# Expert feed-forward in 24 written-out blocks of two sizes, in one program block with the routing

**Trace summary.** The page is one execution under the profiler, slowest core; times in us unless marked ns, Lnnn a source line. Parts: engine busy times, 40 slices in busy tenths (PEclk is TensorE's granted clock), DMA queues, the critical chain, the costliest instruction groups (busy, mean ns, idle before and its releaser), DMA issues. The chain is left out here.

```text
span 1469.9 us, 23670 instructions
## 1 busy us (share of the span) xinstructions
PE 1208.4 (82%) x7855; PEld 940.4 (64%) x7855; DVE 1093.8 (74%) x1835; ACT 913.1 (62%) x1118; POOL 518.4 (35%) x559
## 2 busy tenths in 40 slices
PE   6999995399999990859999994399964299999991
PEld 5999994399999990524334331233323199999991
DVE  6478776688988985336769888367787588889884
ACT  3555554166666652399999943699741166666661
POOL 3432110335445524013322442035531334554444
PEclk9999998599999995879999997699985599999996
DMA  6222201567777844123333230277821457777755
GB/s 149 40 45 43 44 1 58 172 200 251 248 232 241 248 129 157 43 86 143 143 143 143 117 140 0 86 252 263 292 79 58 166 184 231 236 256 250 232 167 178
DMA packets 114600, 225.82 MB, mean 154 GB/s; under 512 B 15192, under 2 KB 86256, under 8 KB 106096
## 3 DMA queue, kind: packets, MB, share of 16 engines
q1 hardware_dynamic: 102672, 191.79, 38.4%
q0 software_dynamic: 11136, 32.52, 8.2%
q10 hardware_dynamic: 736, 0.80, 0.2%
HBM read 179.40 MB, written 54.07 MB: 159 GB/s over the span
## 5 line engine op out<-in xcount | busy, mean ns | idle before, releaser
L1122 ACT ACTIVATE hid_x<-ps_hx,b_sb 128x256 f32<-128x256 f32 x368 | 154.2, 472 | 177.3 <-PE ps_hx L984 177.3
L1497 POOL COPY near<-xn 128x64 f32<-128x64 f32 (+1 forms) x128 | 121.6, 959 | 289.5 <-PE ps_att_enc L1527 169.1
L982 PE MATMUL ps_yx<-w_hi_x,hid_hi_x 128*128 128x256 f32 x736 | 207.8, 282 | 0.0
L982 PE MATMUL ps_hx<-rows_hi_x,w_hi_x 128*128 128x256 f32 x736 | 205.2, 279 | 2.8 <-DVE rows_lo_x L1147 2.8
L984 PE MATMUL ps_hx<-rows_hi_x,w_lo_x 128*128 128x256 f32 x736 | 204.8, 278 | 0.0
L983 PE MATMUL ps_hx<-rows_lo_x,w_hi_x 128*128 128x256 f32 x736 | 204.6, 278 | 0.0
L983 PE MATMUL ps_yx<-w_lo_x,hid_hi_x 128*128 128x256 f32 x736 | 204.1, 277 | 0.0
L984 PE MATMUL ps_yx<-w_hi_x,hid_lo_x 128*128 128x256 f32 x736 | 203.9, 277 | 0.0
L1597 DVE TENSOR_TENSOR edge<-edge,adjT 128x2048 f32<-128x2048 f32 x64 | 147.2, 2319 | 56.0 <-ACT edge L1465 55.9
L1459 ACT ACTIVATE edge<-f,f_half 128x2048 f32 x96 | 185.9, 1987 | 0.0
L1465 ACT ACTIVATE edge<-edge 128x4096 f32<-128x4096 f32 x48 | 172.5, 3602 | 0.0
(11 more groups left out here) (284 smaller groups left out, 2753.6 us busy)
## 6 DMA issues: line engine op xcount, KB each, us to landing
kept_dram<-x SPq DMA_DIRECT2D x32, 1024.0 KB, 3.9
x<-kept_dram SPq DMA_DIRECT2D x32, 1024.0 KB, 4.9
xn<-in_L_ffn_w SPq DMA_DIRECT2D x23, 1024.0 KB, 5.7
xnT<-in_L_ffn_w SPq DMA_DIRECT2D x23, 1024.0 KB, 7.1
xn<-in_L_ffn_W SPq DMA_DIRECT2D x23, 1024.0 KB, 5.6
xnT<-in_L_ffn_W SPq DMA_DIRECT2D x23, 1024.0 KB, 7.2
adj_b<-in_adj POOLq DMA_DIRECT2D x16, 512.0 KB, 5.1
got_c<-results SPq DMA_DIRECT2D x16, 512.0 KB, 7.7
```

The source lines that it names most:

```text
L982: nc.tensor.matmul(out, w_hi, x_hi, start=start, stop=False)
L1122: nc.scalar.activation(hid[:, m, :], ps_h[:, m, :], ACT.Relu, bias=b1_sb[:, u, m:m + 1]).then_inc(hid_full, 1)
L1497: nc.gpsimd.tensor_copy(g.near[:, j % g.NEAR, 0:DH], k.xn[:, j, ds((hp * 2 + q) * DH, DH)]).then_inc(near_ready, 1)
```

**Old kernel.**

- median of 3 runs: 1472.09 us (1465.75 to 1473.38)
- profiled execution, its own time: 1471.67 us
- its span: 1469.9 us
- PE busy: 1208.4 us (82%)
- DVE busy: 1093.8 us (74%)
- ACT busy: 913.1 us (62%)
- POOL busy: 518.4 us (35%)
- DMA: 225.82 MB, mean 154 GB/s; highest slice 292 GB/s

**Reference program.**

```python
gate_probs = jax.nn.softmax(x @ gate_w + gate_b, axis=-1)     # 8 experts
top_v, top_i = jax.lax.top_k(gate_probs, 2)
...
for e in range(8):
    ce = jnp.sum(jnp.where(top_i == e, top_w, 0.0), axis=-1)
    h = jax.nn.relu(x @ w1[e] + b1[e])                         # 256 -> 1024
    ye = h @ w2[e] + b2[e]                                     # 1024 -> 256
    out = out + ce[..., None] * ye
```

**Change tried.** Slots are laid out in up to 39 tiles instead of 46: each expert's pairs of full or begun tiles go to 15 blocks of two tiles, its odd tile to one of 9 blocks of one tile. Blocks 0 to 17 alternate (single, pair), 18 to 23 are pairs. A block of one tile does its first product as a plain fp32 product straight from the loaded w1, with no high and low part of w1 or of the rows; its second product stays split in three. Each of the 24 blocks still loads one w1 and one w2. Routing and experts are one program block with no barrier between them, all 24 blocks are written out (no hardware loop, no copies of token and row numbers), the biases have semaphores of their own, and the routing has more small steps on tables 39 instead of 46 wide.

```diff
-NB = (TOP * N + E * (BLK - 1)) // BLK
-ST = NB * BT
+ST = (TOP * N + E * (P - 1)) // P
+PAIR_BLOCKS = (ST - E) // BT
+SINGLE_BLOCKS = ST - BT * PAIR_BLOCKS
+BLOCKS = PAIR_BLOCKS + SINGLE_BLOCKS
...
+    pair = [b % 2 == 1 or b >= 2 * SINGLE_BLOCKS for b in range(BLOCKS)]
...
+                def hidden(b):
...
+                        for c in range(KC):
+                            if pair[b]:
+                                ins = split_products(nc, ps_h[:, m, :], (w1_hi[:, c, part], w1_lo[:, c, part]),
+                                                     (rows_hi[:, u, c, :], rows_lo[:, u, c, :]), c == 0, c == KC - 1)
+                            else:
+                                ins = t.matmul(ps_h[:, m, 0:P], w1_sb[:, u, c, part], rows_full[:, c, :], start=(c == 0), stop=(c == KC - 1))
...
+                high_w2(0, 0)
+                turned_rows(0)
+                high_w1(1)
+                for b in range(BLOCKS):
+                    cols = tiles[b] * P
+                    act.wait_ge(b1_in[b % 2], 16 * (b // 2 + 1))
+                    for m in range(FT):
+                        if m % 2 == 0:
+                            act.wait_ge(hid_ps, b * QUADS + m // 2 + 1)
...
+                        s.activation(hid[:, m, 0:cols], ps_h[:, m, 0:cols], ACT.Relu, bias=b1_sb[:, b % 2, m:m + 1]).then_inc(hid_full, 1)
+                        if m == 3:
+                            high_w2(b, 1)
+                    if b + 1 < BLOCKS:
+                        turned_rows(b + 1)
+                        if pair[b] and next_pair[b] is not None:
+                            high_w1(next_pair[b])
+                        high_w2(b + 1, 0)
...
+                pool.wait_ge(xn_out, 64)
+                pool.wait_ge(tokens_ready, 1)
+                gather(0)
+                gather(1)
+                pool.wait_ge(tokens_ready, 2)
+                for b in range(BLOCKS):
+                    if b + 2 < BLOCKS:
+                        pool.wait_ge(turned, b + 1)
+                        gather(b + 2)
+                    pool.wait_ge(y_sb, tiles_to[b + 1])
...
+                def load_w1(b):
+                    u, a = b % 2, b - 2
+                    expert_of[b] = e = sp.value_load(k.expert[0:1, place_of[b]:place_of[b] + 1], min_val=0, max_val=E - 1)
+                    if a >= 0 and pair[a]:
+                        sp.wait_ge(w1_split, 2 * pairs_to[a] + 2)
+                    elif a >= 0:
+                        sp.wait_ge(hid_ps, (a + 1) * QUADS)
+                    sp.dma_start(w1_sb[:, u], w_first[ds(e, 1)].rearrange("o (c p) f -> p (o c) f", p=P)).then_inc(w1_in[u], 16)
...
+                for b in range(BLOCKS):
+                    load_w1(b)
+                    if b < 2:
+                        load_b1(b)
+                        load_w2(b)
+                    else:
+                        load_w2(b)
+                        load_b1(b)
+                    if b:
+                        load_b2(b - 1)
```

More of the change, by code:

```diff
@@ L734, in load_expert @@
[L734 to L749, removed]
@@ L752, in phase_route, with phase_moe @@
-def phase_route(k, layer, w):
-    nc = k.nc
-    name = f"r{layer}"
-    NX = 4
+def phase_moe(k, layer, I, c, cctx):
+    nc = k.nc
+    name = f"m{layer}"
+    NX = 4
+    HC = FT // 2
+    QUADS = FT // 2
+    w_first, w_second, w_b2 = ((I["L0_ffn_w1"], I["L0_ffn_w2"], I["L0_ffn_b2"]) if layer == 0 else
+                               (I["L1_ffn_W1"], I["L1_ffn_W2"], I["L1_ffn_b2"]))
+    pair = [b % 2 == 1 or b >= 2 * SINGLE_BLOCKS for b in range(BLOCKS)]
+    tiles = [BT if p else 1 for p in pair]
+    pairs_to = [sum(pair[:b]) for b in range(BLOCKS + 1)]
+    tiles_to = [sum(tiles[:b]) for b in range(BLOCKS + 1)]
+    place_of = [pairs_to[b] if pair[b] else PAIR_BLOCKS + b - pairs_to[b] for b in range(BLOCKS)]
+    tile0 = [BT * pairs_to[b] if pair[b] else BT * PAIR_BLOCKS + b - pairs_to[b] for b in range(BLOCKS)]
+    same_to = [sum(tiles[b % 2:b:2]) for b in range(BLOCKS + 2)]
+    next_pair = [next((a for a in range(b + 1, BLOCKS) if pair[a]), None) for b in range(BLOCKS)]
+    last_pair = [max([a for a in range(b) if pair[a]], default=None) for b in range(BLOCKS)]
+    last_single = [max([a for a in range(b) if not pair[a]], default=None) for b in range(BLOCKS)]
@@ L769, in phase_route @@
[L769 to L776, removed]
@@ L785, in phase_route, with rsb @@
-        ps_xn = ctx.enter_context(nc.psum_tensor("ps_xn_" + name, [P, NX, 512], F32))
+        with ExitStack() as route_ctx:
+            def rsb(nm, shape, dt=F32):
+                return route_ctx.enter_context(nc.sbuf_tensor(f"{nm}_{name}", shape, dt))
+            logit_rows = rsb("logit_rows", [P, 512])
+            logit, prob = rsb("logit", [P, NT, E]), rsb("prob", [P, NT, E])
+            total_p, ratio = rsb("total_p", [P, NT]), rsb("ratio", [P, NT])
+            top, top_i = rsb("top", [P, NT, E]), rsb("top_i", [P, NT, E], U32)
+            pick = rsb("pick", [P, NT, TOP])
+            hot = rsb("hot", [P, TOP, NT, E], BF16)
+            both = rsb("both", [P, NT + 1, E], BF16)
+            over, counts = rsb("over", [P, E, 2 * E]), rsb("counts", [P, E, 2])
+            before, begins = rsb("before2", [P, 2, E, E]), rsb("begins", [P, 2, E])
+            paired, pairs_end, singles_at, shift = rsb("paired", [P, E]), rsb("pairs_end", [P, E]), rsb("singles_at", [P, 1]), rsb("shift", [P, E])
+            late, base, slot_e = rsb("late", [P, NT, E]), rsb("base", [P, NT, E]), rsb("slot_e", [P, TOP, NT, E])
+            slot_f, tile_m, place = rsb("slot_f", [P, TOP, NT]), rsb("tile_m", [P, TOP, NT]), rsb("place", [P, TOP, NT])
+            tile_b = rsb("tile_b", [P, TOP, NT], BF16)
+            at_tile = rsb("at_tile", [P, TOP, NT, ST], BF16)
+            tile_id, tile_i = rsb("tile_id", [P, TOP, NT, ST], BF16), rsb("tile_i", [P, TOP * NT * ST], I32)
+            tile_hot = rsb("tile_hot", [P, TOP, NT, 2, ST], BF16)
+            lane_hot = rsb("lane_hot", [P, TOP, NT, P], BF16)
+            holder, token_f, wrap, empty = (rsb(s, [P, ST]) for s in ("holder", "token_f", "wrap", "empty"))
+            ends, begun = rsb("ends", [P, 2, E]), rsb("begun", [P, 1])
+            passed, single, past = rsb("passed", [P, BLOCKS, E]), rsb("single", [P, SINGLE_BLOCKS, E]), rsb("past", [P, SINGLE_BLOCKS])
@@ new lines, in phase_moe @@
+        c.got = cctx.enter_context(nc.sbuf_tensor("got_" + name, [P, NT // FOUR, TOP, FOUR, D], F32))
+        c.fetched = [k.sem(f"fetched{q}_{name}") for q in range(NT // FOUR)]
+        w1_sb = k.xn[:].rearrange("p (u c m) d -> p u c (m d)", u=2, c=KC)
+        w2_sb = k.xnT[:].rearrange("p u (m d) -> p u m d", d=D)
+        b1_sb, b2_sb = k.b1_sb, k.b2_sb
+        w1_hi, w1_lo = sb("w1_hi", [P, KC, F], F32R), sb("w1_lo", [P, KC, F], F32R)
+        w2_hi, w2_lo = sb("w2_hi", [P, FT, D], F32R), sb("w2_lo", [P, FT, D], F32R)
@@ new lines, in phase_moe @@
+        rows = sb("rows", [P, 2, BT, D])
+        rows_hi, rows_lo = sb("rows_hi", [P, 2, KC, BLK], F32R), sb("rows_lo", [P, 2, KC, BLK], F32R)
+        rows_full = sb("rows_full", [P, KC, P])
+        hid = sb("hid", [P, FT, BLK])
+        hid_hi, hid_lo = sb("hid_hi", [P, FT, BLK], F32R), sb("hid_lo", [P, FT, BLK], F32R)
+        res = sb("res", [P, 2, BT, D])
+        ps_xn = ctx.enter_context(nc.psum_tensor("ps_xn_" + name, [P, NX, 512], F32))
+        ps_t = ctx.enter_context(nc.psum_tensor("ps_t_" + name, [P, 512], F32))
@@ L843, in _, with turn @@
                 ins.then_inc(holder_ps, 1)
+                def turn(b):
+                    u = b % 2
+                    pe.wait_ge(rows_in[u], 16 * (same_to[b] + tiles[b]))
+                    if pairs_to[b]:
+                        pe.wait_ge(rows_split, pairs_to[b])
+                    if b - pairs_to[b]:
+                        pe.wait_ge(rows_copied, b - pairs_to[b])
+                    for c in range(KC):
+                        for s in range(tiles[b]):
+                            ins = t.transpose(ps_t[:, c * BLK + s * P:c * BLK + (s + 1) * P], rows[:, u, s, c * P:(c + 1) * P], k.ident[:])
+                    ins.then_inc(turned, 1)
@@ new lines, in hidden @@
+                def hidden(b):
+                    u = b % 2
+                    if pair[b]:
+                        pe.wait_ge(rows_split, pairs_to[b] + 1)
+                    else:
+                        pe.wait_ge(rows_copied, b - pairs_to[b] + 1)
+                        pe.wait_ge(w1_in[u], 16 * (b // 2 + 1))
+                    for m in range(FT):
+                        part = slice(m * P, (m + 1) * P)
+                        if pair[b] and m % HC == 0:
+                            pe.wait_ge(w1_split, 2 * pairs_to[b] + m // HC + 1)
+                        if b and m % 2 == 0:
+                            pe.wait_ge(hid_full, (b - 1) * FT + m + 2)
+                        for c in range(KC):
+                            if pair[b]:
```

(181 more changed lines are left out.)

325 lines of the change are left out of this document (50 added, 275 removed).

**Forecast.** TensorE was taken to bound the expert phases: 34 us less per layer plus 4 us per layer at the start gave about 76 us, less 16 us for weight loads, 60 us gained. Forecast 1412 us, range 1388 to 1438.

**Effect.** The edit saved 0.94% of the run time.

| | before | changed |
|---|---|---|
| median of 5 runs each | 1471.38 us | 1456.92 us |
| range | 1465.75 to 1473.38 | 1453.84 to 1460.64 |
| ratio, 95% interval | | 0.9906 (0.9879 to 0.9934) |
| span of the profiled execution | 1469.9 us | 1458.9 us |

The time fell by 0.9%. The forecast was 1412 us with a range of 1388 to 1438 us.

What follows compares the result with a forecast made beforehand.

Steps and rivals of the forecast that it cites:

- TensorE was the bound before, and fewer tiles need less of it: Expert phases: TensorE busy all the time at full clock; removing 7 tiles of 46 leaves it 225 us, 34 us less per layer.
- About 8 us per layer given back because the weight loads become the limit: 18 alternating blocks: 47 MB in 157 us needs 300 GB/s, so loads limit and the stretch takes about 165 us.
- A pair block stays at 11.3 us: Expert phases, two-tile blocks: 96 products and 4 transposes at 0.1127 us each, 11.3 us of TensorE as before.
- A single block costs 6.2 us of TensorE: Expert phases, one-tile blocks: plain fp32 products 3.3 us, 24 split products and two transposes 2.9 us.
- 4 us gained per layer at the start, and a first block shorter by 5.1 us: Experts' start: 4 us barrier and copy go, against some 2 us routing and later weights; first block has one tile.
- The way to the other side: Expert phases: loads stay at 240 GB/s, each of 24 blocks costs 11.3 us, start gain lost: 1494 us; slower given 0.03.

**Why the prediction was wrong.**

The main cause of the measured outcome: in the blocks that alternate between one and two tiles, the kernel runs at the pace of a circle of waits around one weight load, 20.4 us per pair and single block, and not at TensorE's. The changed program issues the w1 load of the next pair block 6.8 us after its buffer is free, behind the next single block's w1 and w2, and ScalarE waits for it ahead of the single block's relu. With that one load issued earlier, and nothing else changed, the kernel took 1422.2 us instead of 1456.92 us, and the period fell to 18.9 us. A second cause, by estimate at least as large a part of the distance from the forecast, is that the same products follow each other more slowly than before (0.120 us instead of 0.1134 us); why, the runs leave open.

- **TensorE was the bound before, and fewer tiles need less of it: right.** It was busy 40 of 40 us before at full clock. With the load moved it is busy 39.96 of 40 us again, and the stretch from the first to the last result takes 233.3 us against 250.1 us before.
- **About 8 us per layer given back because the weight loads become the limit: the right place, the wrong mechanism and size.** The prediction took the loads' rate as the limit, about 290 GB/s, and gave the 18 alternating blocks 165 us, 18.3 us per pair and single, where TensorE wanted 157 us; measured were 20.5 us. The loads were late through the order of issue. The DMA engines moved 217 to 421 GB/s in slices of 1.1 us when they had work and all but stood still for 4 to 5 us of every 20; with the load earlier they carried 275 to 281 GB/s with TensorE fed nearly all the time. Order, not rate, cost 16.8 us in layer 0 (250.1 - 233.3) and 15.5 us in layer 1 (249.7 - 234.2). The step that failed is "the weight loads become the limit": a ceiling was read from means over 36.7 us slices, and the order of SyncE's program with its waits was not followed through one period. Whether the loads could also have kept up at the 300 GB/s that the forecast asked of them, no run shows, since TensorE itself was slower than reckoned.
- **A pair block stays at 11.3 us: wrong.** It takes 12.0 us in the tail of six pair blocks, where TensorE is never idle. Product follows product every 0.120 us instead of 0.1134 us, both at a granted clock of 1.00. The 8 singles and 15 pairs between the first and the last result of a layer are 8 x 24 + 15 x 96 = 1632 split products; 0.0066 us each makes 10.8 us per layer, which the sum left out. (The prediction's own division is slightly off too, 356 in 40 us being 0.1124 us each and not 0.1127; 355 give 0.1127. It moves a layer by less than 1 us.)
- **A single block costs 6.2 us of TensorE: nearly.** Its 32 plain records start every 0.112 us and take 3.6 us until the next work starts (346.56 to 350.13 us), where 3.3 us was reckoned, some 2 us per layer in all; the rest is the slower spacing above.
- **4 us gained per layer at the start, and a first block shorter by 5.1 us: the parts foreseen, the sum too high.** The barrier and copy went (gather 1.1 us after the token numbers instead of 4.0 us) and the routing on VectorE cost 2.4 us where 2 us was reckoned, but the first product came only 2.65 us earlier in layer 0 and 1.1 us in layer 1. The first block, from its first product to its result, became shorter by 3.2 us in layer 0: its plain products ran mostly at a granted clock of 0.50 and took 6.2 us, where the same 32 take 3.7 us later at 1.00. So the first result came 5.8 us earlier in layer 0 and 4.8 us in layer 1, where 9.1 us each were counted. In the changed kernel this is nearly the whole gain.
- **The way to the other side** (every one of 24 blocks costs 11.3 us, 1494 us) did not come. A pair and a single together took 20.5 us, between the 17.5 us of TensorE's work that the forecast gave them and the 22.7 us that two blocks took before.

From first to last result of a layer the forecast comes to 225 - 6.2 + 8 = 227 us; 250.1 us was measured in layer 0. Of these 23 us, 8.8 us are the late w1 (16.8 us where 8 us was allowed), 10.8 us the slower split products, 2 us the plain ones, and somewhat over 1 us is not assigned. The late w1 is shown by a run; that the slower products cost their full 13 us is an estimate from counts and spacings.

What stays open is why split products follow each other every 0.120 us here. It is not the written-out program: the kernel before with TensorE's part written out took 1473.0 us at 0.1134 us, and the changed kernel with TensorE in a loop 1455.74 us at 0.120 us. It is not the single blocks beside them or the DMA traffic: the spacing is 0.120 us in the tail of pairs too, also from 520 to 540 us, where the DMA share is 0.18. One shift of all expert buffers by 32 bytes (1422.44 us with the load moved) and the PSUM order of before (1426.08 us) did not alter it either; other layouts were not tried. The kernel before itself changes between two levels: in layer 0 two and a half blocks at 0.118 us, one at 0.1134 us, one at 0.118 us, then 0.1134 us up to the last block's outputs, which are at 0.118 us again. Each change falls between a block's first and second product, and in layer 0 of the same kernel with TensorE's part written out they fall at the same blocks.

The Trainium skill, "TensorE: Matmul & The Clock Gate", section "Back-to-back issue gap", gives N / 2.4 + 2.5 ns as the gap of an isolated warm product, which for 256 columns makes 109 ns by estimate, and says that in a stream of weight loads and products the spacing is set by both, with 81 ns measured at 128 columns and 131 ns at 512. The split products here are such a stream: at clock 1.00 their 113.4 ns before and 120 ns after lie above the isolated gap and between the two measured figures. The page gives no sustained figure for 256 columns, and nothing in it tells the two spacings apart.

The Trainium skill, "DMA: Bandwidth & Descriptors", section "Queues, rings and completion order", says that each DMA engine takes up the descriptors of a ring in order. The trace fits this: the pair's w1, issued 4.8 and 2.4 us behind two loads of 1 MB, was waited for until 10.2 us after its issue, where the median landing of a w1 in that layer was 6.1 us. It does not prove it, since gathers and result rows used the same DMA engines.

**What to carry to other kernels.**

When blocks of unequal size alternate, follow one whole period through the queue that issues the loads: each load waits behind every wait ahead of it in the program, and one that stands behind the others' waits can set the pace of all engines while the DMA share reads 0.75. Issue loads in the order in which their buffers come free and their users need them. A mean DMA share below one is no proof of room or of a limit; look at slices of a microsecond for standstill and full speed. Here the trace of the kernel before would have told it: between 395 and 430 us its DMA engines moved between 0 and 435 GB/s in slices of 0.9 us, far above the 290 GB/s that the forecast took as the ceiling.

**What the runs showed of the hardware that was not expected.**

The DMA engines of one core moved up to 421 GB/s in slices of 1.1 us in the changed kernel and up to 435 GB/s in slices of 0.9 us in the kernel before, against 292 GB/s in the highest 36.7 us slice of either. The same fp32r product of 256 columns, at granted clock 1.00 and without waits, has more than one steady spacing: 0.1134 and 0.118 us within the kernel before, 0.120 us in the changed one, 6% more for no cause that these runs found. In the kernel before, each stretch at one level holds for at least half a block, 48 products. A hardware loop and a written-out program gave TensorE the same speed (0.1134 us from product to product; 1471.26 and 1473.0 us, ratio 0.9997).
